# Splitting half of a product into fp32r, moving its inputs ahead, and moving a division to another engine

## The chip, the core and the metric

The kernel runs on one core of a Trainium2 chip. A core has TensorE (matrix products, into PSUM), VectorE, ScalarE and GpSimd (elementwise work; GpSimd also issues the indirect DMAs here) and SyncE, which issues most plain DMAs. Each engine works through its own queue in order; semaphores join them. The metric is the device time of one launch in microseconds (us), the median of several runs; lower is better.

## The reference

Two layers of gated cross attention, each followed by a mixture of experts, on 32 batches of 100 tokens of 256 numbers, with 361 context rows of 192 numbers a batch:

```python
x = x + tanh(g_xattn[0]) * L0_xattn(layernorm(x), ctx)          # 8 heads of 64
x = x + tanh(g_ffn[0])   * L0_ffn(layernorm(x))                 # 8 experts, top 2, width 512
x = x + tanh(g_xattn[1]) * L1_xattn(ctx, layernorm(x), mask)    # 4 heads of 64, keys: context and latents
x = x + tanh(g_ffn[1])   * L1_ffn(layernorm(x))                 # 16 experts, top 4, width 256
```

The last line, which the change touches most, computes for each expert e

```python
h = silu(x2 @ W1[e].T + b1[e]) * (x2 @ W3[e].T + b3[e])
y = y + (h @ W2[e].T + b2[e]) * we[:, None]      # we: the token's weight for e, 0 if not chosen
```

and the second attention divides its softmax by the row sums before it multiplies by the values.

## The kernel before

Four blocks of code follow one another: `attention0`, `experts(..., 0)`, `attention1`, `experts1`. In each block every engine has its own list of steps, written out by hand with the waits; a block ends for all engines when the last has come to its end.

**Second attention (`attention1`).** One batch an iteration, software-pipelined over some five batches. For each of two pairs of heads: scores into PSUM, `maxes` on VectorE (mask and maximum), `exps` on ScalarE (L1271, writes `prob` in place and sums rows), `reciprocals` on VectorE (L1375), `normalise` on GpSimd (L1566: `prob` times the reciprocal), `p_transpose` on TensorE (L1161), `p_transposed` on ScalarE (L1276, PSUM to SBUF), `values` on TensorE. GpSimd's queue also has four indirect scatters a batch (L1574, each token's row into the region of each of its four experts in DRAM), the mask (L1545), and small roots. SyncE loads the context of a batch (`load_c`) after the mask of two batches before is made; VectorE's `ctx_stats` (L1325) waits for that load, and `y_norm` (L1393, the row that `y_transpose` L1194 takes) follows it in VectorE's queue. At the end SyncE and ScalarE each write eight "empty" tails of regions by DMA (L1023, semaphore `emptied`), and SyncE's list ends with a wait for all sixteen (L1076).

**Last stage (`experts1`).** 115 tiles (`NT`) of 128 rows of one expert each, in the order of the regions; the last ones are empty. `xr` is a ring of eight slots (`RING`). For tile j:

- SyncE loads 128 rows of 273 numbers into slot j % 8, once the scatter of tile j - 8 has landed (L1974, L1978).
- TensorE transposes them (`x_transpose`, L2014); ScalarE copies the result to SBUF (L1986).
- TensorE: `up`, two fp32 products of 128 x 128 by 128 x 512 (L2023; the trace shows two passes each, so four matmuls).
- VectorE adds the bias (`biased`, L1936); ScalarE takes the gate function (`silu`, L1990); VectorE multiplies (`hidden`, L1943).
- TensorE transposes (`h_transpose`, L2031); ScalarE copies (L1996); TensorE: `down` (L2040).
- VectorE adds a bias and weighs the rows (`weighted`, L1947 and L1952).
- GpSimd adds the rows into the output with an indirect DMA (L1919). It waits for the scatter two tiles before; at the first tile of an expert, whose tokens may stand in the tile before, it waits for that one (L1914).

TensorE's loop, and VectorE's after the first tile:

```python
# TensorE                              # VectorE
x_transpose(j + 1)                     biased(j + 1)
down(j - 2)                            weighted(j - 2)
h_transpose(j - 1)                     hidden(j + 1)
up(j + 1)
```

The first expert stage (`experts(..., 0)`) already uses split products: each operand is a high part rounded to fp32r and a low part, the difference, also in fp32r, and three products replace one in fp32 (L1811 to L1813). Its weights are split by ScalarE (L321) and VectorE (L329).

Of the kernel before, what the change touches and what calls it, by code (L numbers as in the profile page):

```python
# [20 lines left out]
P = 128  # L21
# [42 lines left out]
def build(nc, a, out):  # L64
# [20 lines left out]
    with top:  # L85
# [8 lines left out]
            wq1=sb("wq1", [P, 2, I1]), wkv1=sb("wkv1", [CK, 2, 2 * I1]), wlkv1=sb("wlkv1", [P, 2, 2 * I1]),  # L94
            wo1=sb("wo1", [P, 2, D]), wr1=sb("wr1", [P, 2, E1]), bo1=sb("bo1", [N, D]),
            cx_g=sb("cx_g", [CK, 2]), cx_b=sb("cx_b", [CK, 2]), lt_g=sb("lt_g", [P, 2]), lt_b=sb("lt_b", [P, 2]),
# [5 lines left out]
        c["late_w2_at"] = c["expert_at"] + 4 * (E0 * 4 * F0 + (E0 - LATE_W2) * 4 * D)  # L102
        c["wk0"] = c["expert_w"][:, 0:2 * I0].rearrange("p (k n) -> p k n", k=2)
# [20 lines left out]
        with second:  # L124
            sb, ps, sem = maker(second)
            c.update(late=sb("late", [P, 3 * E1 * F1]), bias_in=sem("bias_in"))
            attention1(nc, maker, a, dram, c)
            experts1(nc, maker, a, dram, c)
# [811 lines left out]
def attention1(nc, maker, a, dram, c):  # L940
# [9 lines left out]
    with stack:  # L950
# [38 lines left out]
        stored, plan, emptied = sem("stored1"), sem("plan1"), sem("emptied")  # L989
# [35 lines left out]
        with nc.Block() as block:  # L1025

            @block.sync
            def _(s):
# [47 lines left out]
                s.wait_ge(emptied, 16 * E1)  # L1076
# [154 lines left out]
            def _(s):  # L1231
# [41 lines left out]

                def p_transposed(b, p):
                    s.wait_ge(t_mm, pairs * b + p + 1)
                    s.activation(pT[:, p % 2, :, :, :], psT[0:CH, :, 0:nch * N].rearrange("p h (j n) -> p h j n", j=nch), ACT.Copy).then_inc(t_out, 1)  # L1276
# [16 lines left out]
                for i in range(-3, B + 1):  # L1293
# [8 lines left out]
                    at(i + 1, k_transposed, 1)  # L1302
                    at(i, exps, 1)
# [3 lines left out]
                    at(i + 2, qkv, 2)  # L1307
                    at(i + 2, square, 0, 3, "kv1", ssA, sqA)
# [215 lines left out]
            def _(g):  # L1524
# [37 lines left out]
                def normalise(b, p):  # L1562
                    g.wait_ge(rcp_done, pairs * b + p + 1)
                    for h in range(2):
                        q = 2 * p + h
                        g.tensor_scalar(prob[:, q, :], prob[:, q, :], rc[:, q:q + 1], 1.0, ALU.mult, ALU.mult).then_inc(prob_done, 1)  # L1566

# [11 lines left out]
                for i in range(-3, B + 4):  # L1579
                    at(i, add_bias)  # L1580
                    at(i - 4, scatter, 2)
                    at(i - 1, normalise, 1)
                    at(i - 4, scatter, 3)
                    at(i - 3, scatter, 0)
                    at(i + 1, rms, 0, 3, ssA, rkA)
                    at(i + 1, rms, 3, 5, ssB, rkB)
                    at(i + 1, mask)
                    at(i - 3, scatter, 1)
                    at(i + 3, x_norm)
                    at(i - 1, y_norm)  # L1590
                    at(i, normalise, 0)
                    at(i + 3, ctx_norm)
# [288 lines left out]
def experts1(nc, maker, a, dram, c):  # L1881
# [6 lines left out]
    with stack:  # L1888
        sb, ps, sem = maker(stack)
        psX, psG, psH, psD = ps("psX1", [P, 512]), ps("psG1", [P, 2, 512]), ps("psH1", [P, 512]), ps("psD1", [P, 2, 512])  # L1890
        xr = sb("xr", [P, RING, ROW])
        xT = sb("xgT1", [P, 2, 2, P])
        pre = sb("pre1", [P, 2, 2 * F])
        b2, b13 = bias_views(c)
        gate, hid, hT = sb("gate1", [P, 2, F]), sb("hid1", [P, 2, F]), sb("hT1", [P, 2, KF, P])
# [6 lines left out]
        x_out, g_out, h_out = sem("x_out1"), sem("g_out1"), sem("h_out1")  # L1902
        pre_done, hid_done, yb_done, y_done = sem("pre_done1"), sem("hid_done1"), sem("yb_done1"), sem("y_done1")

        with nc.Block() as block:
# [22 lines left out]
            def _(v):  # L1928
                def expert(j):
                    return v.value_load(tile_e[0:1, j:j + 1], min_val=0, max_val=E - 1)  # L1930

                def biased(j, e):
                    v.wait_ge(g_mm, j + 1)
                    if j >= 2:
                        v.wait_ge(g_out, j - 1)
# [3 lines left out]
                def hidden(j):  # L1939
# [3 lines left out]
                    v.tensor_tensor(hid[:, j % 2, :], pre[:, j % 2, F:2 * F], gate[:, j % 2, :], ALU.mult).then_inc(hid_done, 1)  # L1943
# [9 lines left out]

                e_of = [expert(j) for j in range(2)]
                v.wait_ge(c["bias_in"], 16 * BIAS_LOADS)
                biased(0, e_of[0])
                hidden(0)
                for j in range(NT):
                    if j + 1 < NT:
# [11 lines left out]
            def _(s):  # L1971
                for j in range(NT):
# [8 lines left out]
            def _(s):  # L1981
                def x_transposed(j):
# [3 lines left out]
                    s.activation(xT[:, j % 2, :, :], psX[:, 0:2 * P].rearrange("p (k n) -> p k n", k=2), ACT.Copy).then_inc(x_out, 1)  # L1986

                def silu(j):
                    s.wait_ge(pre_done, j + 1)
                    s.activation(gate[:, j % 2, :], pre[:, j % 2, 0:F], ACT.Silu).then_inc(g_out, 1)  # L1990
# [6 lines left out]

                x_transposed(0)
                for j in range(NT):
                    if j + 1 < NT:  # L2000
                        x_transposed(j + 1)
# [6 lines left out]
            def _(t):  # L2008
                def x_transpose(j):
                    t.wait_ge(rows_in[j % 4], 16 * (j // 4 + 1))  # L2010
                    if j >= 1:
                        t.wait_ge(x_out, j)
                    for k in range(2):
                        mm = t.transpose(psX[:, k * P:(k + 1) * P], xr[:, j % RING, k * P:(k + 1) * P], ident[:, :])  # L2014
                    mm.then_inc(x_mm, 1)

                def up(j, e):
# [80 lines left out]
```

## Time and profile before

| | |
|---|---|
| runs | 2054.12, 2057.28, 2057.55 us; median 2057.28 |
| profiled execution | 2055.72 us, of it 2054.0 between the first and the last instruction |
| mean granted TensorE clock | 0.965 of full |
| busy: TensorE | 1906.1 us (93%) |
| busy: VectorE | 1398.5 us (68%) |
| busy: GpSimd | 1149.6 us (56%) |
| busy: ScalarE | 932.2 us (45%) |

In the trace PE is TensorE, PEld its weight loads, DVE VectorE, ACT ScalarE, POOL GpSimd, SP SyncE; L followed by a number is a line of the kernel. The ends of matmuls are modelled, and they overlap, so the distance between starts says more than a duration. The clock is given as a share of 2.4 GHz. Second attention takes up about 1060 to 1680 us of the span, the last stage 1687 to 2054.

### The profile page before, as it was taken

To read this page: it belongs to the slowest core of one execution; us is meant where nothing else is said; L and a number is where in the kernel's file an instruction comes from. 1 tells how busy PE (TensorE), PEld (TensorE's weight loads), DVE (VectorE), ACT (ScalarE), POOL (GpSimd) and SP (SyncE) were. 2 spreads that over 40 slices of the span, in tenths; PEclk is the share of its full clock that TensorE was granted. 3 is DMA by queue.
4 is the path that set the end of the run, shared out by engine and by line. 5 is a ranking of instruction groups with operands and counts; after the bars stand their busy time and mean duration, and the time that the engine had idled before them with its cause. 6 is when DMAs were issued, how large, how long until landed. Compare 5 with 4: busy or idle time off the path is not lost. (4 is left out here: it accounts for less than half of the span.)

```text
span 2054.0 us, 40737 instructions
## 1 busy us (share of the span) xinstructions
PE 1906.1 (93%) x11674; PEld 1362.5 (66%) x11674; DVE 1398.5 (68%) x4211; ACT 932.2 (45%) x2321; POOL 1149.6 (56%) x1374
## 2 busy tenths in 40 slices
PE   5999999999999389999969999999999839999997
PEld 4888888888887278888735555555555526666664
DVE  4888888888888632233247888888888735556555
ACT  2444444444444323333247666666666514333332
POOL 2354544444444335555447888888888734555454
PEclk9999999999999599999979999999999859999999
DMA  5111111111116223333311111111111954555554
GB/s 145 50 44 33 41 28 41 28 41 28 41 28 227 54 43 52 51 52 52 50 37 36 45 57 53 55 45 57 53 55 53 318 176 73 88 94 89 94 91 72
DMA packets 138410, 142.28 MB, mean 69 GB/s; under 512 B 31658, under 2 KB 128658, under 8 KB 137816
## 3 DMA queue, kind: packets, MB, share of 16 engines
q1 hardware_dynamic: 98586, 92.90, 15.5%
q0 software_dynamic: 37888, 44.51, 13.6%
q10 hardware_dynamic: 1726, 2.28, 0.4%
q8 instruction: 107, 1.75, 0.4%
q14 instruction: 103, 0.84, 0.1%
HBM read 89.88 MB, written 51.94 MB: 69 GB/s over the span
## 5 line engine op out<-in xcount | busy, mean ns | idle before, releaser
L901 POOL TENSOR_SCALAR prob<-prob,rc 100x363 f32<-100x363 f32 x256 | 154.6, 616 | 316.1 <-DVE rc L719 309.9
L1919 POOL DMA_INDIRECT out<-y,xr x115 | 177.9, 1547 | 194.6 <-DVE y L1952 126.8
L623 ACT ACTIVATE prob<-psS,nm 100x361 f32<-100x361 f32 x256 | 141.7, 559 | 176.4 <-DVE nm L714 173.0
L2023 PE MATMUL psG<-expert_w,xgT 128*128 x460 | 218.3, 597 | 1.3 <-ACT xgT L1986 1.3
L1124 PE MATMUL psJ<-wkv,cTn 96*121 96x512 f32 x384 | 177.6, 599 | 0.0
L1661 POOL DMA_INDIRECT acc<-y,slots x57 | 90.6, 1589 | 136.4 <-DVE y L1720 123.6
L1936 DVE TENSOR_TENSOR pre<-psG,late 128x512 f32<-128x512 f32 x115 | 79.6, 692 | 127.1 <-PE psG L2023 118.5
L1574 POOL DMA_INDIRECT rows<-row,pos_of x128 | 137.4, 1074 | 35.5 <-issue 28.3
L1697 DVE TENSOR_TENSOR hid<-psU,gate 128x512 f32<-128x512 f32 x57 | 39.5, 693 | 159.2 <-PE psU L1813 159.2
L1986 ACT ACTIVATE xgT<-psX 128x256 f32<-128x256 f32 x115 | 44.2, 384 | 205.0 <-PE psX L2014 165.4
L1553 POOL TENSOR_TENSOR rk<-rk,neghalf 121x12 f32<-121x12 f32 x64 | 126.9, 1983 | 5.3
L1250 ACT ACTIVATE late<-psJ 121x512 f32<-121x512 f32 (+2 forms) x160 | 88.1, 551 | 70.4 <-PE psJ L1124 69.7
L2040 PE MATMUL psD<-expert_w,hT 128*128 x460 | 118.8, 381 | 1.2 <-ACT hT L1996 0.7
L725 DVE COPY pT<-psT 121x600 f32<-121x600 f32 x128 | 99.4, 776 | 26.6 <-PE psO L539 25.7
L2023 PEld LDWEIGHTS psG<-expert_w,xgT 128*128 128x128 f32 x460 | 78.9, 192 | 57.7 <-issue 57.7
L714 DVE TENSOR_REDUCE nm<-psS 100x2 f32<-100x722 f32 x128 | 115.4, 901 | 1.5 <-PE psS L516 1.4
L1851 PE MATMUL psD<-expert_w,hT 128*128 x456 | 108.1, 380 | 1.6 <-ACT hT L1773 1.6
L526 PE MATMUL psT<-ident,prob 100*121 100x100 f32 x768 | 106.4, 274 | 2.7 <-DVE pT L725 2.6
L1124 PEld LDWEIGHTS psJ<-wkv,cTn 96*121 96x121 f32 x384 | 66.1, 184 | 64.4 <-issue 64.2
L628 ACT ACTIVATE oT<-psO 128x100 f32<-128x100 f32 x128 | 32.4, 253 | 159.5 <-PE psO L539 158.9
L526 PEld LDWEIGHTS psT<-ident,prob 100*121 100x121 f32 x768 | 96.1, 186 | 11.1 <-issue 2.3
L1271 ACT ACTIVATE late<-late,nm,rk 100x484 f32<-100x484 f32 x128 | 99.7, 786 | 6.1 <-DVE nm L1370 6.1
(312 smaller groups left out, 5249.3 us busy)
## 6 DMA issues: line engine op xcount, KB each, us to landing
xr<-rows SPq DMA_DIRECT2D x115, 136.5 KB
expert_w<-in_L_ffn_moe_w SPq DMA_DIRECT2D x8, 1024.0 KB
late<-in_ctx SPq DMA_DIRECT2D x32, 181.5 KB
cT<-in_ctxT SPq DMA_DIRECT2D x32, 180.5 KB, 3.2
cT<-in_ctxT SPq DMA_DIRECT2D x64, 90.2 KB, 3.1
expert_w<-in_L_ffn_moe_w SPq DMA_DIRECT2D x8, 512.0 KB
expert_w<-in_L_ffn_W1T SPq DMA_DIRECT2D x16, 256.0 KB
expert_w<-in_L_ffn_W3T SPq DMA_DIRECT2D x16, 256.0 KB
```

Source lines behind the costliest of these rows:

```text
L526: mm = t.transpose(psT[0:CH, h, j * N:(j + 1) * N], prob[:, (2 * p + h) % 4, j * CH:(j + 1) * CH], ident[0:N, 0:N])
L623: s.activation(prob[:, q, 0:S], psS[0:N, h, 0:S], ACT.Exp, bias=nm[:, q:q + 1], accum_out=rs[:, q:q + 1]).then_inc(exp_done, 1)
L714: v.tensor_reduce(nm[:, q2:q2 + 2], psS[0:N, :, 0:S], AX, ALU.max, negate=True).then_inc(max_done, 1)
L901: g.tensor_scalar(prob[:, q, :], prob[:, q, :], rc[:, q:q + 1], 1.0, ALU.mult, ALU.mult).then_inc(prob_done, 1)
L1124: mm = t.matmul(ph[0:rows, 0:cols], lhs, wt[:, k, :], start=k == 0, stop=k == 1)
L1271: s.activation(prob[:, hh, :], prob[:, hh, :], ACT.Exp, bias=nm[:, hh:hh + 1], scale=rk[0:N, b % 3, 0, hh:hh + 1], accum_out=rs[:, hh:hh + ...
L1553: g.tensor_tensor(rk[:, b % 3, lo:hi, :], rk[:, b % 3, lo:hi, :], neghalf[0:CH, 0:1].unsqueeze(2).to_broadcast([CH, hi - lo, H1]), ALU.pow ...
L1574: g.indirect_dma_start(rows, bass.IndirectOffsetOnAxis(pos[:, b % 4, k:k + 1], 0), row[:, b % 4, :], None).then_inc(slots_out[b % 2], 16)
L1851: mm = t.matmul(psD[:, r, 0:D], hT[:, r, k, :], w2[:, bass.ds(e, 1), k, :], start=k == 0, stop=k == KF - 1)
L1919: g.indirect_dma_start(acc, bass.IndirectOffsetOnAxis(row_token[:, j % RING, :], 0), y[:, j % 4, :], None, compute_op=ALU.add).then_inc(sc ...
L2023: mm = t.matmul(psG[:, r, :], xT[:, r, k, :], w13[:, bass.ds(e, 1), k, :], start=k == 0, stop=k == 1)
L2040: mm = t.matmul(psD[:, r, 0:D], hT[:, r, k, :], w2[:, bass.ds(e, 1), k, :], start=k == 0, stop=k == KF - 1)
```

## The change

- In `up`, the half of the inner dimension with k = 0 is split: `w_hi` (a new array) is that half of the weights rounded to fp32r, and the weights themselves are replaced in place by the difference; `x_hi` and `x_lo` likewise. Three fp32r products take the place of one fp32 product; k = 1 stays in fp32.
- ScalarE and VectorE make `w_hi` and the difference at the start of the stage, in four parts. ScalarE's one copy of a transposed input becomes two, and VectorE gets `low`, the difference of 128 columns. PSUM for the transposes grows from one bank to two.
- The inputs are transposed two tiles ahead instead of one, and ScalarE's copies move with them. The ring keeps its eight slots.
- `xr` and `pre` move onto memory that second attention's weights held; the gate function writes in place.
- The wait for the empty tails moves from the end of `attention1` to SyncE's list in `experts1`.
- `normalise` of second attention moves from GpSimd to ScalarE.

```diff
 # attention1, SyncE
                 s.wait_ge(stored, 16 * B)
-                s.wait_ge(emptied, 16 * E1)
 # attention1, ScalarE
+                def normalise(b, p):
+                    s.wait_ge(rcp_done, pairs * b + p + 1)
+                    for h in range(2):
+                        hh = 2 * p + h
+                        s.activation(prob[:, hh, :], prob[:, hh, :], ACT.Copy, scale=rc[:, hh:hh + 1]).then_inc(prob_done, 1)
...
                     at(i + 1, k_transposed, 1)
+                    at(i, normalise, 0)
                     at(i, exps, 1)
...
                     at(i + 2, qkv, 2)
+                    at(i, normalise, 1)
                     at(i + 2, square, 0, 3, "kv1", ssA, sqA)
                     at(i, p_transposed, 0)
 # attention1, GpSimd
-                        g.tensor_scalar(prob[:, q, :], prob[:, q, :], rc[:, q:q + 1], 1.0, ALU.mult, ALU.mult).then_inc(prob_done, 1)
...
-                    at(i - 1, normalise, 1)
...
-                    at(i, normalise, 0)
 # experts1
-        psX, psG, psH, psD = ps("psX1", [P, 512]), ps("psG1", [P, 2, 512]), ps("psH1", [P, 512]), ps("psD1", [P, 2, 512])
-        xr = sb("xr", [P, RING, ROW])
+        psX, psG, psH, psD = ps("psX1", [P, 2, 512]), ps("psG1", [P, 2, 512]), ps("psH1", [P, 512]), ps("psD1", [P, 2, 512])
+        w_hi = sb("w13_hi1", [P, E, 2 * F], F32R)
+        xr = nc.alloc_sbuf_tensor_at("xr", [P, RING, ROW], F32, offset=c["dead_at"])
 # VectorE
+                def low(j):
+                    v.wait_ge(x_high, j + 1)
+                    v.tensor_tensor(x_lo[:, j % 2, :], psX[:, 0, 0:P], x_hi[:, j % 2, :].bitcast(F32), ALU.subtract).then_inc(x_low, 1)
...
-                        v.wait_ge(g_out, j - 1)
+                        v.wait_ge(hid_done, j - 1)
...
+                for q in range(4):
+                    v.wait_ge(w_high, q + 1)
+                    v.tensor_tensor(w13[:, 4 * q:4 * q + 4, 0, :].bitcast(F32R), w13[:, 4 * q:4 * q + 4, 0, :],
+                                    w_hi[:, 4 * q:4 * q + 4, :].bitcast(F32), ALU.subtract).then_inc(w_low, 1)
                 e_of = [expert(j) for j in range(2)]
+                low(0)
+                low(1)
...
                 for j in range(NT):
+                    if j + 2 < NT:
+                        low(j + 2)
                     if j + 1 < NT:
                         biased(j + 1, e_of[j + 1])
 # SyncE
+                s.wait_ge(c["emptied"], 16 * E1)
                 for j in range(NT):
 # ScalarE
-                    s.activation(xT[:, j % 2, :, :], psX[:, 0:2 * P].rearrange("p (k n) -> p k n", k=2), ACT.Copy).then_inc(x_out, 1)
+                    s.activation(x_hi[:, j % 2, :], psX[:, 0, 0:P], ACT.Copy).then_inc(x_high, 1)
+                    s.activation(xT[:, j % 2, :], psX[:, 1, 0:P], ACT.Copy).then_inc(x_out, 1)
...
-                    s.activation(gate[:, j % 2, :], pre[:, j % 2, 0:F], ACT.Silu).then_inc(g_out, 1)
+                    s.activation(pre[:, j % 2, 0:F], pre[:, j % 2, 0:F], ACT.Silu).then_inc(g_out, 1)
...
+                s.wait_ge(c["experts1_loaded"], 16 * W1_LOADS)
+                for q in range(4):
+                    s.activation(w_hi[:, 4 * q:4 * q + 4, :], w13[:, 4 * q:4 * q + 4, 0, :], ACT.Copy).then_inc(w_high, 1)
                 x_transposed(0)
+                x_transposed(1)
                 for j in range(NT):
-                    if j + 1 < NT:
-                        x_transposed(j + 1)
+                    if j + 2 < NT:
+                        x_transposed(j + 2)
 # TensorE
                     if j >= 1:
+                        t.wait_ge(x_low, j)
                         t.wait_ge(x_out, j)
...
-                    for k in range(2):
-                        mm = t.matmul(psG[:, r, :], xT[:, r, k, :], w13[:, bass.ds(e, 1), k, :], start=k == 0, stop=k == 1)
-                    mm.then_inc(g_mm, 1)
+                    hi, lo = w_hi[:, bass.ds(e, 1), :], w13[:, bass.ds(e, 1), 0, :].bitcast(F32R)
+                    t.matmul(psG[:, r, :], xT[:, r, :], w13[:, bass.ds(e, 1), 1, :], start=True, stop=False)
+                    t.matmul(psG[:, r, :], x_hi[:, r, :], hi, start=False, stop=False)
+                    t.matmul(psG[:, r, :], x_hi[:, r, :], lo, start=False, stop=False)
+                    t.wait_ge(x_low, j + 1)
+                    t.matmul(psG[:, r, :], x_lo[:, r, :], hi, start=False, stop=True).then_inc(g_mm, 1)
...
                 x_transpose(0)
+                x_transpose(1)
+                t.wait_ge(w_low, 4)
                 up(0, expert(0))
                 for j in range(NT):
...
-                        x_transpose(j + 1)
+                    if j + 2 < NT:
+                        x_transpose(j + 2)
                     if j >= 2:
                         down(j - 2, e_down)
```

## Rows read from the trace of the kernel before

**Rows 1.** Windows by stage: us, busy by engine (instructions), clock, DMA share, GB/s

```profile
1100.00:1300.00 200.00, 192.62 (x1177) 115.51 (x1176) 167.01 (x647) 136.61 (x303) 168.14 (x212) 1.00 0.18 51
...
1700.00:1900.00 200.00, 199.99 (x795) 123.11 (x794) 118.96 (x263) 78.27 (x199) 100.22 (x65) 1.00 0.54 87
```

**Rows 2.** The chain that ended last, last stage: start, us, what

```profile
1686.78 2.20 DMA xr<-rows
1690.34 3.53 PE psG L2023 x4
...
1951.92 1.72 PE psG L2023 x4
...
1954.95 1.72 PE psG L2023 x4
...
1986.60 4.50 DMA out<-y,xr
...
1991.95 3.94 DMA out<-y,xr
...
1996.80 2.56 DMA xr<-rows
```

**Rows 3.** Timeline of TensorE, first expert stage: start, us, what

```profile
1003.15 0.39 PE L1811 MATMUL psG<-w_hi,xg_hi 128*128 x1
1003.38 0.39 PE L1812 MATMUL psG<-w_hi,xg_lo 128*128 x1
```

**Rows 4.** By line, 1686 to 1800.6 (weighing: to 1797): count, ns, first and last start

```profile
L1978 SPq DMA_DIRECT2D xr<-rows x39: 259/338/374, 1686.8 to 1800.5; - x39
...
L2014 PE MATMUL psX<-ident,xr x74: 272/273/446, 1689.1 to 1799.1; 128*128 128x128 f32 x74
...
L1952 DVE TENSOR_SCALAR y<-yb,xr x31: 352/353/356, 1703.9 to 1794.6; 128x256 f32<-128x256 f32 x31
```

**Rows 5.** Windows around changes of the clock; columns as in rows 1

```profile
1625.20:1628.64 3.44, 1.49 (x10) 1.14 (x10) 2.48 (x8) 2.03 (x6) 3.13 (x6) 1.00 1.09 350
1628.64:1632.00 3.36, 2.25 (x11) 2.17 (x12) 2.98 (x13) 0.91 (x2) 3.11 (x4) 0.50 0.77 257
...
41.45:44.86 3.41, 3.33 (x14) 3.28 (x14) 2.13 (x7) 1.06 (x4) 1.84 (x4) 0.50 0.02 5
```

**Rows 6.** Timeline of VectorE, one tile of the last stage

```profile
1799.35 0.69 DVE L1936 TENSOR_TENSOR pre<-psG,late 128x512 f32<-128x512 f32 x1 [1.00 <-PE psG L2023]
...
1800.97 0.42 DVE L1943 TENSOR_TENSOR hid<-pre,gate 128x256 f32<-128x256 f32 x1
```

**Rows 7.** Groups by line and form: count, busy us, mean ns, idle before

```profile
L1271 ACT ACTIVATE late<-late,nm,rk 100x484 f32<-100x484 f32 x128 | 99.7, 786 | 6.1 <-DVE nm L1370 6.1
...
L1265 ACT ACTIVATE kT<-psJ 128x484 f32<-128x484 f32 x64 | 36.4, 571 | 12.7 <-PE psJ L1141 12.7
...
L1687 DVE TENSOR_TENSOR xg_lo<-psX,xg_hi 128x256 fp32r<-128x256 f32 x57 | 24.2, 424 | 1.2 <-ACT xg_hi L1756 1.2
...
L329 DVE TENSOR_TENSOR expert_w<-expert_w,w_hi 128x2048 fp32r<-128x2048 f32 x8 | 17.9, 2282 | 2.6 <-PEq L393 2.6
...
L321 ACT ACTIVATE w_hi<-expert_w 128x2048 fp32r<-128x2048 f32 x8 | 14.7, 1896 | 0.0
```

**Rows 8.** Timeline of SyncE's DMA issues, end of second attention

```profile
1671.78 11.12 SPq L1023 DMA_DIRECT2D rows<-rows  x8
```

**Rows 9.** Timeline of one batch of second attention, TensorE, then ScalarE

```profile
1315.26 1.31 PE L1161 MATMUL psT<-ident,late 100*121 100x100 f32 x8
1316.94 0.39 PE L1194 MATMUL psY<-ident,row 100*128 100x100 f32 x2 [0.37 <-DVE row L1393]
...
1322.71 0.99 PE L1161 MATMUL psT<-ident,late 100*121 100x100 f32 x8
...
1319.39 0.18 ACT L1290 ACTIVATE sc<-psY 100x16 f32<-100x16 f32 x1 [1.41 <-PE psY L1200]
...
1320.84 0.82 ACT L1276 ACTIVATE pT<-psT 121x800 f32<-121x800 f32 x1
```

More of the change, by code:

```diff
@@ L93, in build @@
             expert_at=-(-nc.sbuf_base // 32) * 32, expert_w=sb("expert_w", [P, 3 * E0 * 2 * F0]),
-            wq1=sb("wq1", [P, 2, I1]), wkv1=sb("wkv1", [CK, 2, 2 * I1]), wlkv1=sb("wlkv1", [P, 2, 2 * I1]),
+            dead_at=nc.sbuf_base, wq1=sb("wq1", [P, 2, I1]), wkv1=sb("wkv1", [CK, 2, 2 * I1]), wlkv1=sb("wlkv1", [P, 2, 2 * I1]),
             wo1=sb("wo1", [P, 2, D]), wr1=sb("wr1", [P, 2, E1]), bo1=sb("bo1", [N, D]),
-            cx_g=sb("cx_g", [CK, 2]), cx_b=sb("cx_b", [CK, 2]), lt_g=sb("lt_g", [P, 2]), lt_b=sb("lt_b", [P, 2]),
+            dead_end=nc.sbuf_base, cx_g=sb("cx_g", [CK, 2]), cx_b=sb("cx_b", [CK, 2]), lt_g=sb("lt_g", [P, 2]), lt_b=sb("lt_b", [P, 2]),
             qk_g=sb("qk_g", [P, 2]), qk_s=sb("qk_s", [P, 1]),
@@ L102, in build @@
         c["late_w2_at"] = c["expert_at"] + 4 * (E0 * 4 * F0 + (E0 - LATE_W2) * 4 * D)
+        c["dead_bytes"] = c["dead_end"] - c["dead_at"]
         c["wk0"] = c["expert_w"][:, 0:2 * I0].rearrange("p (k n) -> p k n", k=2)
@@ L125, in build @@
             sb, ps, sem = maker(second)
-            c.update(late=sb("late", [P, 3 * E1 * F1]), bias_in=sem("bias_in"))
+            c.update(late=sb("late", [P, 3 * E1 * F1]), bias_in=sem("bias_in"), emptied=sem("emptied"))
             attention1(nc, maker, a, dram, c)
@@ L988, in attention1 @@
         x_in, c_in = sem("x_in1"), sem("c_in1")
-        stored, plan, emptied = sem("stored1"), sem("plan1"), sem("emptied")
+        stored, plan, emptied = sem("stored1"), sem("plan1"), c["emptied"]
         slots_out = [sem(f"slots_out{k}_1") for k in range(2)]
@@ L1560, in add_bias @@
                     g.tensor_tensor(xb[:, b % 2, :], x[:, b % 4, :], bo[:, :], ALU.add).then_inc(xb_done, 1)
[L1562 to L1565, printed above, removed]
-                        g.tensor_scalar(prob[:, q, :], prob[:, q, :], rc[:, q:q + 1], 1.0, ALU.mult, ALU.mult).then_inc(prob_done, 1)
                 def scatter(b, k):
@@ L1889, in experts1 @@
         sb, ps, sem = maker(stack)
-        psX, psG, psH, psD = ps("psX1", [P, 512]), ps("psG1", [P, 2, 512]), ps("psH1", [P, 512]), ps("psD1", [P, 2, 512])
-        xr = sb("xr", [P, RING, ROW])
-        xT = sb("xgT1", [P, 2, 2, P])
-        pre = sb("pre1", [P, 2, 2 * F])
+        psX, psG, psH, psD = ps("psX1", [P, 2, 512]), ps("psG1", [P, 2, 512]), ps("psH1", [P, 512]), ps("psD1", [P, 2, 512])
+        w_hi = sb("w13_hi1", [P, E, 2 * F], F32R)
+        xr = nc.alloc_sbuf_tensor_at("xr", [P, RING, ROW], F32, offset=c["dead_at"])
+        pre = nc.alloc_sbuf_tensor_at("pre1", [P, 2, 2 * F], F32, offset=c["dead_at"] + 4 * RING * ROW)
+        assert 4 * (RING * ROW + 4 * F) <= c["dead_bytes"]
+        x_hi, x_lo, xT = sb("x_hi1", [P, 2, P], F32R), sb("x_lo1", [P, 2, P], F32R), sb("xT1", [P, 2, P])
         b2, b13 = bias_views(c)
-        gate, hid, hT = sb("gate1", [P, 2, F]), sb("hid1", [P, 2, F]), sb("hT1", [P, 2, KF, P])
+        hid, hT = sb("hid1", [P, 2, F]), sb("hT1", [P, 2, KF, P])
         yb, y = sb("yb1", [P, 2, D]), sb("y1", [P, 4, D])
@@ L1902, in experts1 @@
         x_out, g_out, h_out = sem("x_out1"), sem("g_out1"), sem("h_out1")
+        x_high, x_low = sem("x_high1"), sem("x_low1")
+        w_high, w_low = sem("w_high1"), sem("w_low1")
         pre_done, hid_done, yb_done, y_done = sem("pre_done1"), sem("hid_done1"), sem("yb_done1"), sem("y_done1")
@@ L1942, in hidden @@
                         v.wait_ge(h_mm, j - 1)
-                    v.tensor_tensor(hid[:, j % 2, :], pre[:, j % 2, F:2 * F], gate[:, j % 2, :], ALU.mult).then_inc(hid_done, 1)
+                    v.tensor_tensor(hid[:, j % 2, :], pre[:, j % 2, F:2 * F], pre[:, j % 2, 0:F], ALU.mult).then_inc(hid_done, 1)
                 def weighted(j, e):
@@ L2011, in x_transpose @@
                     if j >= 1:
+                        t.wait_ge(x_low, j)
                         t.wait_ge(x_out, j)
                     for k in range(2):
-                        mm = t.transpose(psX[:, k * P:(k + 1) * P], xr[:, j % RING, k * P:(k + 1) * P], ident[:, :])
+                        mm = t.transpose(psX[:, k, 0:P], xr[:, j % RING, k * P:(k + 1) * P], ident[:, :])
                     mm.then_inc(x_mm, 1)
```

## The prediction

> **What bounds the kernel now.** I read first the windows by stage: in second attention and in the last stage TensorE is busy for nearly the whole of every stretch, at full granted clock [rows 1]. So both are paced by it, and what the change gives or takes is TensorE time, unless a wait takes over. The change has little to do with the rest of the span.
>
> Then the chain that ended last, in order of time: through the last stage it is TensorE alone, up products 3.03 us apart and 1.72 us long [rows 2]. The other 1.30 are two transposes and the down product. Only once in the stretch near the end does the chain leave TensorE, for scatters and a row load. That is the place to look, because the change asks for rows earlier.
>
> **The up product.** Before, two fp32 products of 512 columns take 1.72, so 0.86 each. In the first expert stage fp32r products of the same shape start 0.23 apart [rows 3]. After: 0.86 + 3 x 0.23 = 1.55, so TensorE's work for a tile falls from 3.02 to 2.85. If nothing else binds, 115 x 0.17 = 19.5 us are saved.
>
> **The rows come too late.** The ring still has eight slots, and load j+8 waits for the scatter of tile j. Take tile 30. By 1800.6, 37 tiles were transposed, the last (36) at 1799.1, and 39 loads issued, the last (38) at 1800.5; tile 30's result was formed at 1794.6 [rows 4]. TensorE finished the up product of tile 33 two periods ahead of 1799.1, at 1793.0; only then does VectorE take that product out and weigh tile 30, which stands behind it in its queue. So from the end of up 33 to load 38 there are 7.5 us, and 2.2 to 2.6 more to its landing [rows 2]: 9.7 to 10.1, the lead; I take 10.0.
>
> Before, transpose 38 follows up 37, four periods after up 33: 4 x 3.02 = 12.1, so 2.1 us to spare. After, it stands ahead of down 34, transpose 35 and up 37, one tile earlier, three iterations after up 33: 3 x 2.85 = 8.6. The rows are not there; TensorE waits, and all of its queue behind the transpose waits too. The loop then closes over four tiles: lead plus one tile's work, 10.0 + 2.85, so 3.21 a tile against 3.02. Over the 107 tiles after the first eight: 107 x 0.19 = 20 us lost. Ends: lead 9.7 gives 13; a scatter that lands after 4.50 instead of 3.94 us [rows 2] makes it 10.5 and gives 34.
>
> **Changes of expert.** The first scatter of an expert waits until the one before has landed. In the chain one scatter starts at 1986.60, lands 4.50 later, the next starts at 1991.95 [rows 2]: 5.35 apart where 3.2 is the pace, so 2.1 late, and the row load of 1996.80 after it. Today the 2.1 to spare eats this. With nothing to spare such a delay goes round the loop: four chains of tiles are interleaved, the late one stays late, the others win back 0.36 a tile (3.21 less 2.85). There are at most 16 such places (sixteen experts, and the empty tiles at the end). Between nothing and all of 2.1 x 16 = 34, I take half, 1.1 each: 18 us. So the stage is 38 us longer, by waits of some 57 us (38 and the 19.5 saved) in pieces of up to 2 us.
>
> **The clock under such waits.** After a stretch in which TensorE was busy 1.49 of 3.44 us, and idle for the other 1.95, the granted clock was 0.50, that is 1.2 GHz instead of 2.4 [rows 5]. A short stretch at that level lasted 3.41 us, with TensorE busy throughout; it does half the work, so 1.7 us are lost. If each of 16 waits of about 2 us brings one, that is 27 us; TensorE would have stood for rows in part of it anyway, so I count half: 14. Ends: nothing, and 35 such stretches at 60%, 36 us. The Trainium skill, page "TensorE: Matmul & The Clock Gate", section "HAM oscillation — how this bites in real kernels", says that bursts of matmuls with DMA waits between them can find the clock gated down after every wait. By it the dearer end would hold, 22 us above my term; by waits that leave the clock alone, 14 below it. It speaks against this change, and no stretch of the last stage before shows it, since there are no such waits yet.
>
> **VectorE and ScalarE in the last stage.** VectorE's four operations run from 1799.35 to the end of the last, 1801.39 [rows 6], 2.35 after up ends at 1799.05. The new difference of 128 columns follows, and the next input transpose now waits for it too; one of 256 from PSUM takes 0.42 [rows 7], so between 0.15 and 0.42, I take 0.3: 2.65, against 2.85 when the next transpose wants it. Hidden by TensorE's up product, with 0.2 to spare; with 0.42 and the wake-up of the engine 0.05 may show, and only where rows are there: 115 x 0.05 = 6 at most. ScalarE's copy is split in two; it stands ahead of the gate function, which VectorE needs only after weighing: hidden. The gate written in place changes nothing in the order; the additions wait for a product two tiles back.
>
> **Start of the stage.** Four conversions on ScalarE, 1.90 each, and four subtractions on VectorE, 2.28 each [rows 7], now precede the first up product: 1.9 + 4 x 2.28 = 11.0. They cannot start until the block before ends. The wait for emptied slots leaves that block, but SyncE and ScalarE issue these DMAs until 1682.9 [rows 8], so it ends near 1683.5. The first up product is at 1694.5 instead of 1690.34 [rows 2], 4.2 late; the first iterations hold no down product and the second input is ready, which gives back about 1: +3.5. Ends: 0 and +6. On SyncE the moved wait holds back only the row loads, which wait for the same slots as before; the first comes at 1686.78 at the latest [rows 2], inside the 11 us. So this edit gains nothing.
>
> **Division on ScalarE.** Four divisions a batch leave GpSimd's queue, between its scatters, and enter ScalarE's. The form is not in the trace: from a plain copy of 484 columns, 0.57, to the exponential, 0.79 [rows 7]; I take 0.65, two 1.3. For heads 0 and 1 they come right after the key copies, so the transposes of p start about as early as now. These take 1.31 in all where the second ones take 0.99 [rows 9], since their second head comes late. Then the next transpose waits 0.37 for VectorE's normalised row, late since VectorE sits behind a context load that is issued after GpSimd's mask; with two divisions less ahead of it, 1.3, the mask comes earlier. Of these 0.69 I take 0.55 as won. What comes: for heads 2 and 3 the divisions stand ahead of the squares and the copy of p. From the sigmoid's exponential at 1319.39 to the end of that copy are 2.27 [rows 9], with 1.3 more 3.57; TensorE comes to the second p transposes 3.32 after (1322.71): 0.25 of new wait. That leaves 0.3 a batch; with 30 steady batches of 32, 9 us gained. Ends: 0.55 a batch and no new wait, 16 gained; 0.15 won and 0.25 waited, 3 lost.
>
> **Sum.** Rows +20, changes of expert +18, clock +14, start +3.5, divisions -9: +46.5. The profiled execution is 2055.72 us (span 2054.0 and 1.7 around it), 1.6 below the median 2057.28 of the runs shown; 2055.7 + 46.5 = 2102. A difference of 0.2%, 4 us, is about what a measurement of this kernel can tell.
>
> **Rivals.** (1) Rows bind, but the clock holds: 2102 - 14 = 2088. For it: waits are short and between dense products. Chance 0.28. (2) Rows bind and the clock falls at most waits: 2102 + 22 = 2124. For it: rows 5. Chance 0.13. (3) Other side: the rows land in time, because scatters farther apart land faster or a load issues sooner than I read. Below a lead of 3 x 2.85 = 8.6 TensorE paces the stage: 2055.7 - 19.5 + 3.5 - 9 = 2031. Change and no change meet where the stage gives back the 5.5 that divisions and start gain: 3.02 + 5.5/115 = 3.07 a tile, lead 4 x 3.07 - 2.85 = 9.4, without delays at experts. Against it: the two landings shown, 2.20 and 2.56, and scatters of 3.94 and 4.50 us. Chance 0.10 for below. (4) Rows cost only the loop and the experts' delays heal, divisions gain 16: 2055.7 + 20 + 3.5 - 16 = 2063, down to no change with a lead of 9.7: chance 0.06, half of it within 0.2%. Forecast: 0.43.
>
> Faster is rival 3, 0.10; same 0.03; slower the rest, 0.87. The range leaves out rival 3 and the lower half of rival 4, 0.13, and the highest of rival 2, 0.05: 2063 to 2126.
>
> **What would show it.** Right: the last stage's tiles 3.3 to 3.5 us apart, TensorE and its weight loads waiting for the row DMA at the input transposes, some 60 us in total, longest after changes of expert; up products near 1.55; stretches at 0.50 in the last stage; first up product 11 us after its block starts; in second attention batches 0.3 closer together, with the second p transposes waiting for ScalarE's copy. Wrong: a pace of 2.85 without waits for rows, or VectorE's difference as the releaser of the transposes.

## The result, and the profile after

| | before | after |
|---|---|---|
| runs beside each other, median (range) | 2057.41 us (2054.12 to 2059.91) | 2094.68 us (2093.69 to 2102.46) |
| ratio | | 1.0189, 95% interval 1.0168 to 1.0209 |
| profiled execution, its span | 2055.72, 2054.0 us | 2093.69, 2092.0 us |
| start of the span to the first scores of second attention | 1068.0 us | 1065.6 us |
| from there to the start of the plan's last copy | 608.8 us | 601.8 us |
| from there to the first up product | 13.5 us | 18.7 us |
| from there to the end | 363.7 us | 405.8 us |

The changed kernel is 1.9% slower. The last four rows split the 38.0 us between the two spans: -2.4 in parts that the change does not touch, -7.0 in second attention, +5.2 at the start of the last stage, +42.1 within it (each rounded). The plan is the list of tiles, made at the end of the attention block; its last copy is `tile_r`.

Windows by stage of the changed kernel, columns as in [rows 1] (length, then busy time and instructions of TensorE, its weight loads, VectorE, ScalarE and GpSimd, then the granted clock, the DMA share and GB/s):

```profile
1100.00:1300.00 200.00, 196.39 (x1188) 115.89 (x1186) 159.60 (x660) 161.10 (x353) 145.75 (x174) 1.00 0.18 52
1700.00:1900.00 200.00, 175.89 (x771) 120.01 (x770) 120.30 (x297) 71.11 (x236) 92.24 (x60) 1.00 0.50 80
1900.00:2000.00 100.00, 86.79 (x374) 58.60 (x372) 58.37 (x144) 34.34 (x115) 44.42 (x29) 0.98 0.48 78
2000.00:2092.00 92.00, 70.76 (x308) 47.81 (x305) 49.03 (x121) 27.28 (x90) 42.65 (x28) 0.95 0.48 73
```

In 1700 to 1900 TensorE was busy 199.99 of 200 us before [rows 1]; now it is 175.89. No engine has taken its place: VectorE has 120 of 200. The stage is bound by something that is no engine, and the granted clock of this window is 1.00.

The waits of the last stage of the changed kernel (1695 to 2092), by who waited for whom: us in total, times, longest:

```profile
PEld psX L2037 <- DMA xr<-rows: 67.6, 52, 2.6
PE psX L2037 <- DMA xr<-rows: 45.2, 38, 2.1
```

TensorE's weight loads and its matmuls both stand at the input transposes (L2037) until a row load lands. The two lists overlap in part, so their sum is not the loss.

Timeline of TensorE in the changed kernel (start, us, what, idle time before it and what ended it), the input transposes and the last up products of some tiles:

```profile
1743.70 0.39 PE L2050 MATMUL psG<-w_hi,x_lo 128*128 x1
1745.40 0.44 PE L2037 MATMUL psX<-ident,xr 128*128 128x128 f32 x2 [1.32 <-DMA xr<-rows]
...
1748.38 0.38 PE L2037 MATMUL psX<-ident,xr 128*128 128x128 f32 x2
...
1751.23 0.38 PE L2037 MATMUL psX<-ident,xr 128*128 128x128 f32 x2
...
1752.53 1.02 PE L2046 MATMUL psG<-expert_w,xT 128*128 x2
...
1753.85 0.39 PE L2050 MATMUL psG<-w_hi,x_lo 128*128 x1
1756.21 0.44 PE L2037 MATMUL psX<-ident,xr 128*128 128x128 f32 x2 [1.97 <-DMA xr<-rows]
...
1759.18 0.38 PE L2037 MATMUL psX<-ident,xr 128*128 128x128 f32 x2
```

A tile in flow takes 2.85 us (1748.38 to 1751.23), the pace that the prediction gave TensorE. A tile that begins after a wait takes 2.97 to 2.98 (1745.40 to 1748.38, 1756.21 to 1759.18). Ahead of the waits, 1.70 and 2.36 us pass from the start of an up product's last part (L2050) to the next input transpose; in flow it is about 0.24.

The chain that ended last in the changed kernel, same place (start, us, what); before, it held nothing but TensorE here [rows 2]:

```profile
1743.85 3.77 DMA out<-y,xr
...
1748.46 3.78 DMA out<-y,xr
...
1752.97 3.19 DMA xr<-rows
...
1756.21 0.44 PE psX L2037 x2
...
1757.78 0.86 PE psG L2046 x2
...
1759.35 0.22 PE psX L2037 x2
```

This is the loop of the prediction, laid out in time, here at a change of expert: a scatter lands, the next expert's first scatter waits for it and lands, only then is the slot free, the row load is issued and lands 3.19 later, and TensorE, idle meanwhile, goes on.

The start of the last stage in the changed kernel, timelines of several engines:

```profile
1674.24 7.31 ACT L2018 ACTIVATE w_hi<-expert_w 128x2048 fp32r<-128x2048 f32 x4 [19.52 <-PEq L1026]
1676.18 8.90 DVE L1964 TENSOR_TENSOR expert_w<-expert_w,w_hi 128x2048 fp32r<-128x2048 f32 x4 [8.48 <-ACT w_hi L2018]
...
1678.88 0.66 PE L2037 MATMUL psX<-ident,xr 128*128 128x128 f32 x2 [11.96 <-DMA xr<-rows]
...
1685.00 0.28 DVE L1938 TENSOR_TENSOR x_lo<-psX,x_hi 128x128 fp32r<-128x128 f32 x1
1685.38 0.66 PE L2037 MATMUL psX<-ident,xr 128*128 128x128 f32 x2 [5.84 <-DVE x_lo L1938]
1686.17 1.22 PE L2046 MATMUL psG<-expert_w,xT 128*128 x1
```

The first input is there at 1678.88, but the weights are ready only at 1685.1 (1676.18 + 8.90), and the second input transpose, which now stands ahead of the first up product, waits for VectorE's first input difference behind them.

One batch of second attention in the changed kernel, ScalarE, then TensorE, then one weight load; its scores begin at 1300.12 and those of the next batch at 1318.22:

```profile
1309.39 1.28 ACT L1278 ACTIVATE late<-late,rc 100x484 f32<-100x484 f32 x2
...
1314.18 1.28 ACT L1278 ACTIVATE late<-late,rc 100x484 f32<-100x484 f32 x2
1316.09 0.83 ACT L1282 ACTIVATE pT<-psT 121x800 f32<-121x800 f32 x1
...
1310.14 1.25 PE L1161 MATMUL psT<-ident,late 100*121 100x100 f32 x8
1311.23 0.34 PE L1194 MATMUL psY<-ident,row 100*128 100x100 f32 x2
...
1317.06 1.06 PE L1161 MATMUL psT<-ident,late 100*121 100x100 f32 x8
...
1317.03 0.92 PEld L1161 LDWEIGHTS psT<-ident,late 100*121 100x121 f32 x8 [0.76 <-issue]
```

Against [rows 9]: the row transposes (L1194) no longer wait for VectorE (0.37 before). Two divisions take 1.28, as the 1.3 of the prediction.

### The profile page after: what moved, and what is told of

The parts are those of the page before. It is cut to its first block and busy times, and to the rows that moved or that the text cites. A ratio compares the mean times of both kernels' runs of the same rounds, so it can differ in the third digit from the quotient of the medians.

```text
span 2092.0 us, 41319 instructions
## 1 busy us (share of the span) xinstructions
PE 1899.2 (91%) x11789; PEld 1376.2 (66%) x11789; DVE 1399.7 (67%) x4330; ACT 1005.6 (48%) x2568; POOL 1072.9 (51%) x1246
## 5 line engine op out<-in xcount | busy, mean ns | idle before, releaser
L2003 ACT ACTIVATE x_hi<-psX 128x128 fp32r<-128x128 f32 x115 | 31.8, 277 | 221.0 <-PE psX L2037 219.6
L2046 PE MATMUL psG<-expert_w,xT 128*128 x230 | 120.4, 606 | 0.1
L2037 PE MATMUL psX<-ident,xr 128*128 128x128 f32 x230 | 47.5, 289 | 65.3 <-DMA xr<-rows 57.1
```

The source lines that it names most:

```text
L2046: t.matmul(psG[:, r, :], xT[:, r, :], w13[:, bass.ds(e, 1), 1, :], start=True, stop=False)
```

## The experiments

The theory: the rows come late, since a slot is refilled only when its tile's scatter has landed, and the input is now wanted a tile earlier. The rivals: the split's own work sets the pace; the row load or its queue is slow in itself. Medians, ratios to the kernel before with 95% intervals, and the time from the first up product to the end in the profiled execution:

| kernel | median | ratio | first up to end |
|---|---|---|---|
| before | 2056.3 to 2057.5 beside these | 1 | 363.7 |
| the change | 2094.68 | 1.0189 (1.0168 to 1.0209) | 405.8 |
| ring10 | 2039.66 | 0.9897 (0.9870 to 0.9924) | 346.8 |
| one_ahead | 2053.08 | 0.9979 (0.9963 to 0.9995) | 363.0 |
| before_two_ahead | 2107.02 | 1.0233 (1.0204 to 1.0261) | 414.6 |
| before_division | 2048.81 | 0.9952 (0.9937 to 0.9967) | 363.2 |
| two_sums | 2089.67 | 1.0162 (1.0136 to 1.0187) | 399.2 |
| wait_back | 2101.18 | 1.0219 (1.0200 to 1.0238) | 412.0 |
| ring10_one_ahead | 2040.27 | 0.9925 (0.9905 to 0.9944) | 350.4 |
| early_start | 2039.88 | 0.9919 (0.9901 to 0.9936) | 347.0 |
| token_copied | 2038.82 | 0.9910 (0.9893 to 0.9928) | 349.6 |
| early_start_2 | 2037.46 | 0.9904 (0.9888 to 0.9921) | 346.7 |

**Ten slots** (ring10). Room for them was made by moving other tiles, one of them into a table that is dead by then.

```diff
-    KF, RING = F // P, 8
+    KF, RING = F // P, 10
```

> The changed kernel with ten row slots in place of eight; all else as in the change. Theory A (rows late: load j+8 waits for the scatter of tile j, and the input is now transposed a tile earlier): with ten slots the lead of 10.0 us has five tiles of 2.87 us to hide in, 14.4, so even a change of expert (2.1 late) is covered. TensorE paces the stage at 2.87 a tile, first up product to end falls from 405.8 to about 346, the time from 2094 to 2034 (2025 to 2045), and the waits for row loads (67.6 and 45.2 us) all but vanish. Theory B (the split's own copies, subtraction and products pace the stage): stays at 2085 or more. Theory C (the row load is slow in itself, or its queue holds it, so that more slots change nothing): 2085 to 2100, waits for row loads still over 80 us in all.

Measured: 55 us faster than the change, and no wait for row loads left. The window of the stage, and two input transposes of its chain, in that kernel:

```profile
1710.00:1910.00 200.00, 199.95 (x907) 142.46 (x906) 139.48 (x347) 86.43 (x279) 106.68 (x69) 1.00 0.58 94
```

```profile
1805.23 0.22 PE psX L2039 x2
...
1808.08 0.22 PE psX L2039 x2
```

TensorE is busy throughout again, one tile in 2.85. With the split, the copies and the difference unchanged, these do not set the pace, and the DMAs move more at once (94 GB/s against 80). Both rivals fall; the eight slots cost 405.8 - 346.8 = 59.0 us. The cost is read from the stage and not from the whole time, since this profiled execution, the slowest of its four runs, has one batch of second attention of 25.44 us where the others take about 18.1.

**One tile ahead, split kept** (one_ahead). ScalarE's copies and VectorE's difference move with the transposes.

```diff
                         e_up = expert(j + 1)
-                    if j + 2 < NT:
-                        x_transpose(j + 2)
+                        x_transpose(j + 1)
```

> The changed kernel with the inputs transposed one tile ahead again, the split kept; VectorE's subtraction for the next tile stands right behind its bias addition. Theory A: the lead of 10.0 us has four tiles of 2.87 to hide in, 11.5; 1.5 to spare where a change of expert is 2.1 late, so some 0.6 x 16 = 10 us remain: about 2044 (2030 to 2060). Theory B (the split itself is slow): 2085 or more, as VectorE's subtraction now stands nearer to the product that wants it. Theory C: about 2050 too; this run doesn't tell C from A.

Measured 2053, between the expected 2044 and the upper end, 2060. TensorE's waits in that kernel (us in total, times, longest):

```profile
PE psX L2036 <- DMA xr<-rows: 8.2, 10, 2.6
...
PEld psX L2036 <- DMA xr<-rows: 15.5, 18, 3.1
```

The waits are rarer, not gone: 363.0 - 346.8 = 16.2 us are left, almost all that the split earns. Against the kernel with the same distance and ten slots (350.4, below) it is 12.6, where 10 were expected.

**The kernel before, two tiles ahead, nothing else** (before_two_ahead). ScalarE's copies move with the transposes.

```diff
                         e_up = expert(j + 1)
-                        x_transpose(j + 1)
+                    if j + 2 < NT:
+                        x_transpose(j + 2)
```

> The kernel before with only one thing changed: its inputs are transposed two tiles ahead. No split, no weights to prepare, divisions on GpSimd. Theory A: three tiles of 3.02 are 9.1 us against a lead of 10.0, so the loop closes at (10.0 + 3.02) / 4 = 3.26 a tile, 107 x 0.24 = 25 us, and changes of expert add 18: about 2100 (2080 to 2112). Theory B: no change, 2057, or a little faster.

Measured 2107. TensorE's waits there:

```profile
PEld psX L2015 <- DMA xr<-rows: 87.2, 72, 2.8
...
PE psX L2015 <- DMA xr<-rows: 35.2, 43, 2.0
```

The early transposition by itself costs 50 us, without a split and without weights to prepare. That is the cause of the loss.

**Divisions alone** (before_division). Only the parts of the diff in attention1 that move the function normalise.

> The kernel before with only the softmax divisions moved to ScalarE. The prediction took 9 us of gain, the changed kernel's trace shows 7 from the first scores to the plan's last copy: 2050. Rival: the shorter batch there (18.10 against 18.60 us, one steady batch of each) holds for all 30: 15 us, 2042. Rival: the gain in that stretch comes from elsewhere: 2057.

Measured: 8.7 us by the medians, 7 to 13 by the interval of the ratio. The 15 us of the rival are out: before, batches took from 17.4 to 19.3 us, not 18.60 each; now 20 of the 27 steady ones take 18.11.

**No order between experts** (two_sums).

```diff
-                    if 1 <= j < 3: ...
-                    elif j >= 3: ...  g.wait_ge(scattered[(j - 1) % 2], landed)
-                    g.indirect_dma_start(acc, ...
+                    g.indirect_dma_start(acc if j % 2 else dram["acc0"], ...
```

> The changed kernel, but even tiles are added into the first layer's token table and odd ones into the output, and so the wait of an expert's first scatter for the scatter before it falls away. It leaves out the sum of the two tables; loads, products and the size of every scatter stay. Of the 59 us that eight slots cost (405.8 against 346.8 with ten, first up product to end), theory A has two parts: the loop over four tiles, (10.0 + 2.87) / 4 = 3.22 against 2.87, 107 x 0.35 = 37 us, and the changes of expert, 22. Without the second part: 2072 (2062 to 2080). Rival D: all of it comes from the changes of expert, and with none the loop closes at TensorE's 2.87: 2035 to 2045. Rival E: the late scatters at changes of expert heal in the loop and cost nothing: 2088 to 2096.

Measured 2089.7, 5 us under the change (6.6 by first up to end): inside the range of rival E. Taking the wait away wins 5 to 7 us here, and of the 59 us about 52 are left for the loop itself. Theory A had the parts wrong. These 5 to 7 are net: over the tiles with j from 10 to 94 a scatter followed the weighing by 0.76 us on the mean instead of 1.12, but scatters and row loads landed later in this kernel (3.99 against 3.90 us, 2.59 against 2.43). With the landings of the change, an estimate from the 0.35 is 107 x 0.35 / 4 = 9 us.

**The wait put back** (wait_back).

```diff
                 s.wait_ge(stored, 16 * B)
+                s.wait_ge(emptied, 16 * E1)
...
-                s.wait_ge(c["emptied"], 16 * E1)         # experts1, SyncE
```

> The changed kernel with the wait for the emptied slots put back to the end of the attention block. With the weights now prepared between that block and the first up product, the block's end, and with it the first conversion on ScalarE, should come when the last slot has landed, at about 1676.0 by the changed kernel's trace (SyncE's first row address is read at 1675.9) and not at 1674.2: some 2 us later, 2096. Rival: the conversion waits for something else, 2094.

Measured: 6.5 us slower than the change. The first up product comes 20.1 us after the plan's last copy instead of 18.5, 1.6 as expected. The other 6.2 lie behind it (412.0 against 405.8), in the pace of the rows: worked out as in the next section, a tile takes 3.48 us here against 3.42, and 107 x 0.06 = 6. Scatters and loads landed 0.04 us later each, and the granted clock fell to 0.50 in two stretches instead of one. Whether the moved wait has a part in that stays open; the runs of the change itself spread over 9 us.

**Ten slots, one tile ahead** (ring10_one_ahead): the edits of ring10 and one_ahead together.

> Ten row slots and inputs transposed one tile ahead, the split kept. Theory A: with ten slots either distance leaves more than the lead (six tiles, 17.2 us, against 10.0), so the early transposition buys nothing: the same as ten slots alone, 2035 to 2041. Rival: VectorE's subtraction comes too late for the fourth product one tile ahead, and TensorE waits: 2045 or more.

Measured 2040.3, 0.6 us from ten slots with two tiles ahead and inside the uncertainty. By first up to end it is 3.6 longer (350.4 against 346.8), in one profiled execution each; more than that the distance is not worth with slots enough.

**Tokens copied out of the slot** (token_copied), eight slots, two tiles ahead:

```diff
+                    g.wait_ge(x_mm, j + 1)
+                    g.tensor_copy(tok[:, j % 8, :], row_token[:, j % RING, :]).then_inc(tok_done, 1)
...
-                        s.wait_ge(scattered[j % 2], 16 * ((j - RING) // 2 + 1))
+                        s.wait_ge(tok_done, j - RING + 1)
+                        s.wait_ge(y_done, j - RING + 1)
```

> The changed kernel, eight slots and inputs two tiles ahead, but GpSimd copies a tile's 128 token numbers out of its slot, and the slot is refilled once the result is weighed and the numbers are copied, not when the scatter has landed. Theory A (it is the landing of the scatter that keeps the slot): y to scatter 1.1 us and scatter to landing 3.9 fall out of the lead of 10.1, which becomes 5.1; three tiles of 2.87 are 8.6, so TensorE paces the stage, as with ten slots: 2036 to 2042. Rival F (the row loads wait for something else than the scatter's landing, or more of them under way at once land later): 2060 to 2095.

Measured 2038.8, and TensorE has no wait for rows. So it is not the number of slots as such, nor the row load, but the scatter that holds the slot until it has landed: its token numbers are read from there.

**The start** (early_start, then early_start_2), both with ten slots. First the emptying of slots was spread over more queues and over the next block:

```diff
-                empty_tails(s, range(0, E1 // 2))        # and eight on ScalarE
+                empty_tails(s, c, rows, range(0, 4))     # and four on ScalarE
...
+                empty_tails(s, c, rows, range(8, 12))    # next block, SyncE; four on GpSimd
                 s.wait_ge(c["emptied"], ...)
```

> Ten row slots, and the emptying of slots shared out so that it no longer holds the attention block: four each on SyncE and ScalarE before its end, four on SyncE and four on GpSimd in the next block. In the changed kernel ScalarE issues its eight until 1672.5 and converts weights from 1674.24, and the first up product is at 1686.17, 18.5 after the plan's last copy. Here the conversions should start some 5 us sooner, and the first up product 13 to 14 us after the plan's copy: 4 to 5 us under ten slots alone, 2031 to 2036. Rival: GpSimd's four, issued in software, or SyncE's four hold back the row loads, and the start is no earlier: 2037 to 2042.

Measured 2039.9, no gain; the first up product comes 20.8 us after the plan's last copy instead of 18.6, since here the row loads are last (issued from 1686.03, the weights ready at 1687.84, the first rows there at 1688.82). GpSimd's last scatter of the attention and the first conversions in that kernel:

```profile
1668.83 0.99 POOL L1577 DMA_INDIRECT rows<-row,pos_of  x1 [0.30 <-issue]
...
1677.00 7.31 ACT L2024 ACTIVATE w_hi<-expert_w 128x2048 fp32r<-128x2048 f32 x4 [19.58 <-PEq L1027]
```

ScalarE's share was issued by 1669.6, and still it starts at 1677.00. The last scatter landed at 1673.47, 3.53 before. In the change it landed at 1670.72 (conversions 1674.24, 3.52 later), with ten slots at 1680.13 (1683.66, 3.53). So the block ended with GpSimd's wait for its scatters, not with the issue of empty tails. Then that wait was taken off GpSimd, and the empty tails shared 5, 5, 2 and 4:

```diff
-                g.wait_ge(slots_out[0], 64 * (B // 2))
-                g.wait_ge(slots_out[1], 64 * (B // 2))
...
+                for k in range(2):                       # SyncE, ahead of its first row load
+                    s.wait_ge(c["slots_out"][k], 64 * (B // 2))
```

> Ten slots, and the start once more. In the first try the conversions began at 1677.00, 3.5 after the last row scatter of the attention landed (1673.5); in the changed kernel 1674.24 and 1670.7, also 3.5. So what ends that block is GpSimd's wait for its last scatters, not the issue of empty tails. Here GpSimd doesn't wait: SyncE waits for the scatters before its first row load. Of the empty tails SyncE and ScalarE issue five each before the block's end, SyncE two and GpSimd four behind it. Theory: conversions start about 2 us after the plan's last copy, where it was 6.6, and the first up product 14 to 15 after it, where it was 18.6 with ten slots alone: 2035 to 2037. Rival: the block's end costs some 3.5 us whatever comes last, or the loads come last, and the gain stays under 2 us: 2038 to 2041.

Measured 2037.5, 2 us under ten slots alone and inside the uncertainty. Its start; the plan's last copy there ends at 1672.5:

```profile
1677.22 7.31 ACT L2024 ACTIVATE w_hi<-expert_w 128x2048 fp32r<-128x2048 f32 x4 [17.54 <-PEq L1027]
...
1685.07 7.02 SPq L2001 DMA_DIRECT2D xr<-rows  x7
...
1687.32 0.66 PE L2043 MATMUL psX<-ident,xr 128*128 128x128 f32 x2 [15.60 <-DMA xr<-rows]
...
1689.95 2.07 PE L2052 MATMUL psG<-expert_w,xT 128*128 x2
```

The conversions come 4.7 after the plan's copy instead of 6.6, but now the row loads are last, and the first up product comes 17.5 after it: 1.1 us gained, the rival. What bounds the block's end once GpSimd doesn't wait stays open.

## Why the prediction was right, and where its terms were not

**Direction and size.** 2102 was forecast, 2094.7 measured, inside the range. The mechanism, rows late because slots are held by scatters, is shown from four sides: more slots, less distance, slots given back earlier, and the distance alone in the old kernel. The forecast's waits "of some 57 us" are 59.0, what split and slots together earn 363.7 - 346.8 = 16.9 where 19.5 was worked out for the split; the kernel before was not run with ten slots. That the sum came within 10 us has luck in it: for rows, experts and clock it took 20 + 18 + 14 = 52, the stage measured 42.1, and the first part was far too small while the two others were far too large.

**Rows in the loop, +20: too small.** Without the wait between experts the stage is 399.2 - 363.7 = 35.5 longer than in the kernel before. The lead was nearly right. Worked out from the records of 85 tiles of the change (j from 10 to 94; an up product's end is the start of its last part plus 0.23), the mean from the end of up j+3 to the landing of load j+8 is 10.25 us: 2.05 to the end of weighing, 1.12 to the scatter, 3.90 to its landing, 0.76 to the load, 2.43 to its landing. The prediction took 10.0. The step that failed is "The loop then closes over four tiles: lead plus one tile's work, 10.0 + 2.85". A landed row waits another 0.51 for TensorE, which the prediction put at nothing, and from its transpose to the end of the up product are 2.92: 10.25 + 0.51 + 2.92 = 13.68, a quarter is 3.42 and not 3.21. (The three make up four tiles by definition; they say where the time is, not why.) Without the wait between experts (two_sums) the three are 10.14, 0.44 and 2.95, so 3.38: it is no matter of the experts alone. The 2.92 holds the restart after a wait (transposes of 0.44 us in the chain above, where the chain of ten slots has 0.22). Of the 85 rows 39 were taken within 0.12 us of their landing, by a TensorE that stood waiting; the other 46 lay 0.90 us on the mean. That is explained, not tested, by the order: four chains share one queue, so a late row holds up tiles whose rows are there, and an early one gives nothing back. Rival 3, rows in time, needed a lead under 9.4.

**Changes of expert, +18: too large.** 5 to 7 us net, some 9 with the landings of the change (two_sums). That such a delay mostly takes the place of a wait that the loop has anyway is argued, not shown. Loop and experts together come to 42.1, the one stretch at the lower clock included, against 38 forecast.

**Clock, +14: nearly absent.** [Rows 5] show a granted clock of 0.50 after TensorE had idled 1.95 of 3.44 us. In 1700 to 1900 of the changed kernel it idled 24 of 200 us in pieces of up to 1.97, and the clock is 1.00. Between 1691.16, when it rose, and the end of the program the clock fell once, after a wait of 2.13 us for rows that ended at 1915.65 (the stretch before the fall, then the stretch at 0.50; columns as above):

```profile
1913.03:1916.44 3.41, 1.28 (x8) 0.79 (x7) 1.47 (x3) 0.31 (x2) 1.84 (x2) 1.00 0.68 115
1916.44:1919.85 3.41, 3.41 (x9) 1.99 (x8) 0.62 (x2) 0.82 (x3) 1.26 (x1) 0.50 0.56 105
```

That is the 0.98 of 1900 to 2000: one stretch, 1.7 us by the prediction's own price, where half of sixteen were counted. In the same part of the other kernels with inputs two tiles ahead and late rows it fell once (before_two_ahead, two_sums) or twice (wait_back), in one_ahead and in the kernels with rows in time not at all. The 0.95 of the last window is the end of the program, where the kernel before has 0.92 too (2000 to 2054). The Trainium skill, page "TensorE: Matmul & The Clock Gate", section "HAM oscillation — how this bites in real kernels", tells of a kernel whose clock was gated down by the DMA waits between its bursts of matmuls; here one wait of some forty brought it, and the measurement decides. Rival 1 (the clock holds, 2088) came nearest in its mechanism; the time came out above it because loop and start were dearer.

**Start, +3.5: 5.2.** The first up product follows the first conversion by 11.9 us (1674.24 to 1686.17), against 11.0; the rest of the difference is the second input transpose and its wait, ahead of that product. "SyncE and ScalarE issue these DMAs until 1682.9 [rows 8], so it ends near 1683.5" had about the right time from the wrong cause (early_start). "So this edit gains nothing" holds only beside the kernel before: within the change, wait_back has the first up product 1.6 later.

**Divisions, -9: right.** -8.7 alone. In 1100 to 1600, by line and form (count, busy us, mean ns, idle before), first the kernel before:

```profile
L1161 PEld LDWEIGHTS psT<-ident,late 100*121 100x121 f32 x436 | 54.5, 185 | 27.1 <-issue 13.5 <-POOL late L1566 13.5
...
L1194 PEld LDWEIGHTS psY<-ident,row 100*128 100x128 f32 x54 | 5.4, 141 | 12.1 <-DVE row L1393 11.8
```

Then the changed kernel:

```profile
L1278 ACT ACTIVATE late<-late,rc 100x484 f32<-100x484 f32 x108 | 69.4, 697 | 0.0
L1161 PEld LDWEIGHTS psT<-ident,late 100*121 100x121 f32 x432 | 51.8, 184 | 32.8 <-issue 20.5 <-ACT late L1278 9.9
...
L1194 PEld LDWEIGHTS psY<-ident,row 100*128 100x128 f32 x54 | 6.4, 149 | 2.0 <-DVE row L1401 2.0
...
L1408 DVE TENSOR_SCALAR sc<-sc 100x16 f32<-100x16 f32 x27 | 4.9, 180 | 0.0
```

By the weight loads, the row transposes won 10.1 us in 27 batches, 0.37 a batch where 0.55 was forecast, and the transposes of p lost 5.7, 0.21 where 0.25 was forecast. That leaves 0.16 of the 0.3; where the rest of the measured gain lies is not worked out. A wait for the division itself is not new: 13.5 us for GpSimd's before, 9.9 for ScalarE's now. The new wait is the forecast one, at the second transposes of p: in the batch shown above their weight load starts at 1317.03 after 0.76 idle, and the copy of p for which the kernel makes it wait ends at 1316.92 (1316.09 + 0.83), though the profile puts the wait down to "issue".

**VectorE hidden, up product 1.55: right.** With ten slots TensorE is busy 199.95 of 200 us with VectorE's difference in place. In the chain of the change the up product takes from 1757.78 to the next transpose at 1759.35, 1.57.

## What to carry to other kernels

Before an input is asked for earlier, follow its buffer back to whoever frees it: the distance has to be paid in slots, or by freeing them at the last read of the data instead of the landing of a store. Where the lead exceeds the loop, mean latencies gave a pace that was too good (3.21 for 3.42 here); that late arrivals hold up an in-order queue and early ones are not credited is the explanation, not tested. A faster product in a loop bound by data is worth nothing until that is mended: with eight slots and one tile ahead the split left the stage at 363.0 us against 363.7, and it took ten slots (346.8) or freed tokens (349.6) to be 16.9 or 14.1 us faster.

## What the runs showed of the hardware that was not expected

One small operation of VectorE, adding 1 to 100 x 16 numbers, changed its duration when GpSimd's divisions went, though the change does not touch it. The kernel before, by line and form, in the same stretch:

```profile
L1400 DVE TENSOR_SCALAR sc<-sc 100x16 f32<-100x16 f32 x27 | 27.5, 1017 | 0.2 <-ACT sc L1290 0.2
```

It took 1017 ns then, and takes 180 ns now (L1408 above): 0.84 us a batch. In the batch of [rows 9] it ran for 1.23 us from 1319.71, with two of GpSimd's divisions recorded from 1320.02 on. The Trainium skill, page "SBUF — State Buffer", section "Who interferes with whom", says that such an operation of VectorE can contend with GpSimd for a port pair, and that the loser stands still for the whole instruction. The trace agrees as far as it goes: in the kernel before, the operation's 32 durations come in steps, 0.57 us beside one division of GpSimd (7 times), 1.22 or 1.65 beside two (18 of 19 times), 0.16 to 0.44 beside none (6 times), and a division takes 0.68. A longer operation also meets more divisions, and no run here separated the port from the order of the queues.
